# A first stage with part of the modulation sum and twelve value copies on VectorE, and seven buffers ahead of the transposes

**Trace summary.** How to read it: one execution, slowest core, us unless ns; L and a number is a source line. 1 busy time by engine, 2 the same in 40 slices (tenths; PEclk the granted TensorE clock), 3 DMA queues, 4 the chain that set the end, 5 groups by cost and what they waited for, 6 DMA issues and landing times.

```text
span 871.0 us, 12421 instructions; the slowest of 8 cores (865.8 to 871.0 us)
## 1 busy us (share of the span) xinstructions
PE 745.6 (86%) x3552; PEld 263.4 (30%) x3552; DVE 598.1 (69%) x914; ACT 672.7 (77%) x820; POOL 92.5 (11%) x94
## 2 busy tenths in 40 slices
PE   0850898999999999999998999999999778879877
PEld 0320333333333322323323322322222223334332
DVE  6167754366565667776787878878776566788885
ACT  1014784999999999999998999999999992455542
POOL 2030100000010001001010001001000001332331
PEclk9995899999999999999999999999999988989999
DMA  7999353200040005224243125224213231345534
GB/s 207 317 247 170 49 83 63 37 7 13 14 84 8 13 16 103 64 87 87 83 134 55 55 69 116 56 52 89 81 38 110 77 117 49 92 150 170 156 86 169
DMA packets 85249, 79.98 MB, mean 92 GB/s; under 512 B 63296, under 2 KB 71488, under 8 KB 85184
## 3 DMA queue, kind: packets, MB, share of 16 engines
q1 hardware_dynamic: 59024, 46.16, 19.5%
q0 software_dynamic: 26160, 33.04, 16.7%
HBM read 60.31 MB, written 8.39 MB: 79 GB/s over the span
## 4 chain that ended last, share of the span: by engine, by line
PE 61%; DVE 13%; ACT 8%; DMA 7%; issue 6%; SPq 2%; DVEq 1%; ACTq 1%; POOL 0%; POOLq 0%
PE PS L838 24%; PE PS L828 15%; PE PS L858 11%; ACT pr L440 4%; DMA wst<-wmod 3%; DMA x2T<-yr 3%; PE PS L868 3%; DVE x L718 2%; DVE hr L751 2%; DVE hr L748 2%; ACT jkb L455 2%; PE PS L972 2%; PE PS L879 2%; PE PS L776 2%; SPq L221 1%
## 5 line engine op out<-in xcount | busy, mean ns | idle before, releaser
L440 ACT ACTIVATE pr<-PS,negB 128x1024 bf16<-128x1024 f32 x512 | 528.1, 1122 | 18.2 <-PE PS L829 16.6
L838 PE MATMUL PS<-pr,vt 128*128 128x512 bf16 x1024 | 256.6, 384 | 0.3 <-DVE nq L639 0.2
L838 PEld LDWEIGHTS PS<-pr,vt 128*128 128x128 bf16 x1024 | 87.3, 98 | 153.7 <-issue 78.8
L858 PE MATMUL PS<-x2T,wqk 128*128 128x512 bf16 x464 | 128.8, 380 | 0.6 <-DVE vt L627 0.6
L591 DVE RECIPROCAL rt<-rt 128x256 f32<-128x256 f32 x64 | 111.6, 1745 | 0.3
L584 DVE COPY ot<-PS 64x512 f32<-64x512 f32 x64 | 44.1, 689 | 97.6 <-PE PS L838 96.8
L828 PE MATMUL PS<-q_st,k_st 64*128 64x512 bf16 x256 | 77.2, 381 | 14.6 <-ACT pr L440 13.5
L828 PE MATMUL PS<-q_sw,k_sw 64*128 64x512 bf16 x256 | 76.8, 380 | 7.5 <-ACT pr L440 7.5
L829 PE MATMUL PS<-q_sw,k_sw 64*128 64x512 bf16 x256 | 77.7, 383 | 0.0
L829 PE MATMUL PS<-q_st,k_st 64*128 64x512 bf16 x256 | 77.1, 381 | 0.0
L972 PE MATMUL PS<-wtf,qT 128*128 128x512 bf16 x256 | 61.8, 399 | 16.9 <-DVE x L725 16.9
(11 more groups left out here) (118 smaller groups left out, 767.8 us busy)
## 6 DMA issues: line engine op xcount, KB each, us to landing
wst<-wmod POOLq DMA_DIRECT2D x32, 512.0 KB, 4.1
wst<-wmod SPq DMA_DIRECT2D x16, 512.0 KB, 21.7
xr<-x SPq DMA_DIRECT2D x16, 512.0 KB, 3.4
out<-x SPq DMA_DIRECT2D x16, 512.0 KB, 3.4
xt<-x SPq DMA_DIRECT2D x8, 512.0 KB, 13.0
xt<-x POOLq DMA_DIRECT2D x8, 512.0 KB, 8.9
q_sw<-q_st SPq DMA_DIRECT2D x64, 64.0 KB, 2.0
wos<-wo POOLq DMA_DIRECT2D x8, 512.0 KB, 4.9
```

The lines of the kernel that those rows point to most:

```text
L440: a.activation(pr[:, s % 7, :], bank2(2 * (s % 3)), AF.Exp, bias=negB[:, 4 * (p % 2) + qb:4 * (p % 2) + qb + 1], scale=0.125).then_inc(s_e ...
L838: ins = t.matmul(PS[:, 6, :], vt[:, j + 8 * h, p % 4, m], pr[:, s % 7, c], start=(j == 0 and h == 0), stop=(j == 7 and h == 1))
L858: ins = t.matmul(PS[:, 7, :], wqk[:, up % 2, w, k, :], x2T[:, k, ub * 512:(ub + 1) * 512], start=(k == 0), stop=(k == 7))
```

**Old kernel.**

| what | value |
|---|---|
| median of 3 runs | 870.75 us (869.96 to 871.32) |
| profiled execution, its own time | 872.75 us |
| span of its slowest core | 871.0 us (cores 865.8 to 871.0) |
| TensorE matmul busy | 745.6 us (86%) |
| ScalarE busy | 672.7 us (77%) |
| VectorE busy | 598.1 us (69%) |
| mean granted TensorE clock | 0.963 to 0.966 of full speed |

**Computes.**

```python
mod = (silu(c) @ wmod).reshape(8, 6, 1, -1)
sa, ca, ga, sb, cb, gb = (mod[:, i] for i in range(6))
h = layernorm(x) * (1 + ca) + sa
h2 = layernorm(h) * ln_gamma + ln_beta
q, k, v = h2 @ Wq, h2 @ Wk, h2 @ Wv        # 16 heads of 64
x = x + ga * (softmax(q k^T / 8) v @ Wo)
h = layernorm(x) * (1 + cb) + sb
x = x + gb * (ternary_linear(quantise(h)) + bias)
```

**Modification.** Of the eight tiles of wmod that make sa, VectorE sums the first four, each times its column of silu(c), into `acc`, and TensorE adds the partition sum of `acc` with one more pair of matmuls. The loads of wqk and of the last eight tiles of x start after the eighth accumulation; the two halves of wv start after the second and the sixth row tile yr. yr has seven buffers instead of three. Two groups are taken ahead in the first iteration, and the statistics are split and moved within the iterations, as are the scalings. Value copies 8 to 19, those of the second and third block, are VectorE's in iterations 5 to 7.

```diff
-    yr = sb("yr", [128, 3, D], BF16, 176)
+    acc = sb("acc", [128, D], F32, 164)
+    yr = [sb(f"yr{i}", [128, D], BF16, (176, 178, 180, 140, 142, 156, 158)[i]) for i in range(7)]
-    AHEAD = {0: (0,), 1: (1,), 2: (2,), 3: (3,), 4: (4, 5), 5: (6,), 6: (7,)}
+    AHEAD = {0: (0, 1), 1: (2,), 2: (3,), 3: (4,), 4: (5,), 5: (6,), 6: (7,)}
...
             # GpSimd
-            g.wait_ge(s_acc, 10)
+            g.wait_ge(s_acc, 8)
             load_qk(0)
             for i in range(8, NT):
-                if i == 12:
-                    g.wait_ge(s_acc, 16)
                 g.dma_start(xt[i][:, :], x_h[i * 128:(i + 1) * 128, :]).then_inc(d_x[i], 16)
+            g.wait_ge(s_y, 2)
             g.dma_start(wv[:, :, :], ...).then_inc(d_v[0], 16)
+            g.wait_ge(s_y, 6)
             g.dma_start(wv2[:, :, :], ...).then_inc(d_v[1], 16)
-            g.wait_ge(s_y, 6)
...
             # ScalarE
-            a.wait_ge(s_acc, 16)
+            a.wait_ge(s_acc, 13)
             a.activation(sa[:, :], bank2(2), AF.Copy).then_inc(s_sa, 1)
-                if it + 4 < 8:
-                    root1(it + 4)
+                if 2 <= it < 6:
+                    root1(it + 2)
-                if it in (3, 4, 5, 6):
+                if it in (3, 4):
                     for n in range(4 * (it - 3), 4 * (it - 3) + 4):
                         value_out(n)
-                if it == 7:
-                    for n in range(16, 20):
-                        value_out(n)
...
             # VectorE
             for g in range(4):
-                stats(g)
+                stats(g, 0)
+                stats(g, 1)
+
+            for k in range(4):
+                v.wait_ge(d_w[8 + k], 16)
+                if k == 0:
+                    v.tensor_scalar(acc[:, :], wst[8][:, :], sc[:, 0:1], None, ALU.mult
+                                    ).then_inc(s_sm, 1)
+                else:
+                    v.wait_ge(s_sm, k)
+                    v.scalar_tensor_tensor(acc[:, :], wst[8 + k][:, :], sc[:, k:k + 1], acc[:, :],
+                                           ALU.mult, ALU.add).then_inc(s_sm, 1)
             v.wait_ge(s_ca, 1)
             for g in range(4):
                 scale(g)
...
             # in the iterations: stats before, scale after the squares, both for it + 4, become
+                if it == 1:
+                    stats(4, 1)
+                elif it in (0, 2, 3, 4):
+                    stats((4, 0, 5, 6, 7)[it], 0)
                 if it < 8:
                     v.wait_ge(s_r2, it + 1)
...
                 if it in (2, 4, 6):
                     b = (it - 2) // 2
                     gain(b, slice(b * 512, b * 512 + 512), True)
+                if it in (2, 3, 4):
+                    stats(it + 3, 1)
+                if 1 <= it < 5:
+                    scale(it + 3)
+                if it in (5, 6, 7):
+                    vt = (vt0, vt1, vt0)[it - 5]
+                    for i in range(8 if it == 7 else 4, 12 if it == 7 else 8):
+                        n = 4 * (it - 3) + i % 4
+                        v.wait_ge(s_vp, n + 1)
+                        v.tensor_copy(
+                            vt[:, i, :, :].rearrange("p a (t c) -> p a t c", c=64)[:, :, 0:3:2, :],
+                            PS[:, 2 + n % 4, :].rearrange("p (a t c) -> p a t c", t=2, c=64)
+                        ).then_inc(s_vd, 1)
                 if it == 7:
                     gain(3, slice(1536, 1792), False)
...
             # TensorE
-            for n in range(16):
+            for n in (*range(8), *range(12, 16)):
...
+            t.wait_ge(s_sm, 4)
+            for c in range(2):
+                ins = t.matmul(PS[:, 2 + c, :], onesf[:, :], acc[:, c * 512:(c + 1) * 512],
+                               start=False, stop=True)
+            ins.then_inc(s_acc, 1)
```

More of the change, by code:

```diff
@@ L151, in build_nc @@
     d_x = [sem(f"d_x{i}") for i in range(NT)]
-    d_t = [sem(f"d_t{i}") for i in range(3)]
+    d_t = [sem(f"d_t{i}") for i in range(7)]
     d_qk = [sem(f"d_qk{i}") for i in range(2)]
@@ L164, in build_nc @@
     s_e, s_const, s_one, s_acc = sem("e"), sem("const"), sem("one"), sem("acc")
-    s_scb, s_ca, s_sa = sem("scb"), sem("ca"), sem("sa")
+    s_scb, s_sm, s_ca, s_sa = sem("scb"), sem("sm"), sem("ca"), sem("sa")
     s_v1, s_r1, s_t, s_h = sem("v1"), sem("r1"), sem("t"), sem("h")
@@ L168, in build_nc @@
     s_x2, s_kqp, s_kqe = sem("x2"), sem("kqp"), sem("kqe")
-    s_vp, s_ve, s_vl = sem("vp"), sem("ve"), sem("vl")
+    s_vp, s_ve, s_vd, s_vl = sem("vp"), sem("ve"), sem("vd"), sem("vl")
     s_sqr, s_np, s_nm, s_g, s_gs, s_nb = (sem("sqr"), sem("np"), sem("nm"), sem("g"),
@@ L224, in _ @@
                 sy.wait_ge(s_y, i + 1)
-                sy.dma_start_transpose(x2T[:, :, i * 128:(i + 1) * 128], yr[:, i % 3, :]
-                                       ).then_inc(d_t[i % 3], 16)
+                sy.dma_start_transpose(x2T[:, :, i * 128:(i + 1) * 128], yr[i % 7][:, :]
+                                       ).then_inc(d_t[i % 7], 16)
             def swap_q(n, qb):
@@ L364, in value_out @@
             def value_out(n):
-                b = n // 8
-                vt, i = ((vt0, vt1)[n // 4 % 2], 4 * b + n % 4) if n < 16 else (vt0, n - 8)
+                vt, i = (vt0, vt1)[n // 4], n % 4
                 if n == 4:
@@ L409, in _ @@
                     for i in (2 * it, 2 * it + 1):
-                        if i >= 3:
-                            a.wait_ge(d_t[i % 3], 16 * (i // 3))
-                        a.activation(yr[:, i % 3, :], xt[i][:, :], AF.Identity,
+                        if i >= 7:
+                            a.wait_ge(d_t[i % 7], 16 * (i // 7))
+                        a.activation(yr[i % 7][:, :], xt[i][:, :], AF.Identity,
                                      bias=nm2[:, i:i + 1], scale=r2[:, i:i + 1]).then_inc(s_y, 1)
-                if it in (3, 4, 5, 6):
+                if it in (3, 4):
                     for n in range(4 * (it - 3), 4 * (it - 3) + 4):
-                        value_out(n)
-                if it == 7:
-                    for n in range(16, 20):
                         value_out(n)
@@ L491, in _, with stats @@
             ins.then_inc(s_scb, 1)
[L493 to L500, removed]
+            def stats(g, part):
+                i = 2 * g + part
+                v.wait_ge(d_x[i], 16)
+                for c in range(2):
+                    v.bn_stats(bst[:, i % 4, c, :], xt[i][:, c * 512:(c + 1) * 512])
+                if part == 1:
+                    v.drain()
+                    v.bn_aggr(mv1[:, 2 * g, :], bst[:, 2 * g % 4, :, :])
+                    v.bn_aggr(mv1[:, 2 * g + 1, :], bst[:, 2 * g % 4 + 1, :, :]).then_inc(s_v1, 1)
             def scale(g):
@@ L510, in gain @@
                 for i in range(c.start // 128, c.stop // 128):
-                    v.wait_ge(d_t[i % 3], 16 * (i // 3 + 1))
+                    v.wait_ge(d_t[i % 7], 16 * (i // 7 + 1))
                 for k in range(FC):
@@ L532, in _ @@
                                                ).then_inc(s_h, 1)
-                if it + 4 < 8:
-                    stats(it + 4)
                 if it < 8:
@@ L542, in _ @@
                                            ALU.mult, ALU.subtract).then_inc(s_v2, 1)
-                if it + 4 < 8:
-                    scale(it + 4)
+                if it == 1:
+                    stats(4, 1)
+                elif it in (0, 2, 3, 4):
+                    stats((4, 0, 5, 6, 7)[it], 0)
                 if it < 8:
@@ L765, in _ @@
                                    wst[n % 12][:, c * 512:(c + 1) * 512],
-                                   start=(n % 8 == 0), stop=(n % 8 == 7))
+                                   start=(n % 8 == 0 or n == 12), stop=(n == 7))
                 ins.then_inc(s_acc, 1)
+            t.wait_ge(s_sm, 4)
+            for c in range(2):
+                ins = t.matmul(PS[:, 2 + c, :], onesf[:, :], acc[:, c * 512:(c + 1) * 512],
+                               start=False, stop=True)
+            ins.then_inc(s_acc, 1)
             t.wait_ge(s_ca, 1)
@@ L793, in _ @@
                     for i in range(4):
-                        if b > 0:
-                            t.wait_ge(s_ve, 8 * b - 3 + i)
+                        if b == 1:
+                            t.wait_ge(s_ve, 5 + i)
+                        elif b == 2:
+                            t.wait_ge(s_vd, 5 + i)
                         value_unit(4 * b + i, 0, 2 + i)
                 else:
-                    t.wait_ge(s_ve, 20)
+                    t.wait_ge(s_vd, 12)
                     value_unit(12, 0, 4)
@@ L809, in _ @@
                     for i in range(4):
-                        t.wait_ge(s_ve, 8 * b + 1 + i)
+                        if b == 0:
+                            t.wait_ge(s_ve, 1 + i)
+                        else:
+                            t.wait_ge(s_vd, 1 + i)
                         value_unit(4 * b + i, 1, 2 + i)
```

**Estimate beforehand.** The first stage was taken to end as early as TensorE's first block starts, plus a last 3.17 us gap. First gain 7 us sooner, fourth gain 136 against 143.5: net 7.5 us, giving 863.5 us, between 860 and 869.5.

**Outcome.** Change in run time: +1.6%.

The changed kernel takes 882.9 us (882.2 to 889.6, four runs) where the kernel before takes 871.0 us in the same comparison. The ratio, formed over the runs and not from the two medians, is 1.0156, with a 95% interval of 1.0107 to 1.0206. It is slower by some 12 us; 863.5 us had been forecast.

What follows compares the result with a forecast made beforehand.

Steps and rivals of the forecast that it cites:

- At the head: First stage: VectorE's four rows of the sum put the end of scaling near 60 us against 58.5, about 1.5 us lost.
- the end of the first gain: First stage: without ScalarE's wait for a buffer, the first gain ends near 83.5 us instead of 90.5, 7 us sooner.
- the reordered VectorE work ... fits between the blocks: First stage: twelve copies on VectorE, 8.3 us, fit between the blocks, except the last four.
- the last four copies stand ahead of the fourth gain: Before the fourth block: copies at about 131 us precede the fourth gain, which ends near 136 us against 143.5.
- attention behind it keeps its pace: After the first stage: attention runs as before, so all of the net 7.5 us should reach the end.
- The way named for the other side: First stage: transposes queue behind wv, VectorE waits for value units, fourth gain passes 143.5 us: 874 us; slower had 0.09.

**Why the prediction was wrong.**

The main cause of the 12 us is the new order of VectorE's work. With nothing but that order put into the kernel before, it took 879.1 us against 871.2. In several of the kernels some cores got less than TensorE's full clock for part of the time, so the parts are compared by the median span of the cores that did not. By these the loss is 10.5 us (877.4 against 866.9). The head, transfers and buffers, alone with the old order, gave back 2.9 us (864.0). The new order on top of them cost 9.5 us (873.5), of which some 3.4 to 4.4 are a collision of the first gain with GpSimd's fill of the value buffer vt1, measured in the changed kernel by moving the fill. The copies cost 3.9 us on top of that. Each of these differences is good to some 2 or 3 us.

1. At the head, where VectorE takes over four tiles of the modulation sum, the prediction lost 1.5 us. It gained 0.9: the first normalisation started at 57.63 us instead of 58.50, as VectorE had its partial sum done before 44.6 us and its scaling done at 54.3, not at 60. This is a small miss on the safe side.

2. It put the end of the first gain, which releases TensorE, at 83.5 us instead of 90.5. The wait of ScalarE for a buffer did vanish, but the gain ended at 87.0: it began at 81.95, after 4.80 us of waiting for a transpose (those of this stretch took 4.1 to 11.1 us to land, beside the loads of wv), and took 5.03 us instead of 2.67. The fill of vt1 ran from 81.04 for 3.53 us. The fill waits for the sixth row tile and the gain for the transposes of the first four, and the change made them coincide. With the fill two tiles later the gain took 2.67 to 3.07 us. Of the 7 us forecast, 3.4 came on the slowest core and 1.7 by the median of the eight.

3. The step that failed: "the reordered VectorE work ... fits between the blocks". It was added up as busy time, and for nothing but the copies. Where the work stands in VectorE's program is what counted. Before, all statistics and scaling up to group 6 were done when the first gain began. In the changed kernel VectorE stood idle for 4.80 us ahead of that gain with six statistics and four scalings, some 9 us, still to do behind it, and the next two groups were then normalised one at a time (from 91.04 and 102.43 us), where before two had been done together (from 98.97 us). The second block's lead shrank to 1.6 us, and the third was 5.8 us late; by the medians of the eight cores the second had no lead and the third was 4.9 us late. With only the order changed, the first two blocks stand 22.6 to 23.0 us apart instead of 20.2 to 21.8, and the next two 23.7 to 24.9 us instead of 18.0 to 20.2. Which part of the order does it, the place of statistics and scaling or the number of groups taken ahead, stays open. On core 0 of the changed kernel 5.03 us of wait for a transpose stood ahead of the third gain; on the other seven it was 0.7 to 4.4 us, before 0.6 to 2.7.

4. That the last four copies stand ahead of the fourth gain was foreseen, but the sum put the fourth gain's end near 136 us by a lead that did not exist; the block behind it started at 153.5. (The sum also rose from 7 us to 7.5 without a step for the rest.) The mechanism was right: TensorE waits 4.93 us for 0.69 us of copy and 4.18 of gain. Put alone into the kernel before, the copies widen the last spacing by 1.8 us and leave the kernel's time unchanged (ratio 1.0003); in the changed kernel, where they also push the last row tiles back, they cost 3.9 us.

5. That attention behind it keeps its pace was right in this profile: 718.9 us against 720.4. The way named for the other side, transposes behind the loads of wv and copies delaying the fourth gain, with 874 us, was part of the truth and too small; it left out the order.

The kernel with the new head and the old order, with the copies on ScalarE, shows what was left of the gain: its full-clock cores took 864.0 us against 866.9 before, 2.9 us where 7.5 were forecast, so the head's share was mis-sized too. Even that was not the kernel's time, which was 881.8 us, because some cores got 0.81 of TensorE's clock for some 120 us, which the prediction had not considered. And it hung on the fill: with wv loaded early again, the first gain lay beside the fill on every core, and full-clock cores took 869.5 us, 2.8 more than before.

**What to carry to other kernels.**

Work that an in-order engine does while it must wait anyway costs nothing there, and the same work behind the wait can land on the path: before reordering, list what fills each wait, and keep it ahead of the instruction that waits. When a start is moved, look for what else is released by the same event; here a fill on GpSimd met the VectorE operation that it stalled. Judge a multi-core kernel by the granted clock of each core as well as by its span: here cores at a lower clock took 15 us longer, twice the gain that was forecast.

**What the runs showed of the hardware.**

A fill by GpSimd of 3.5 us stalls bf16 `tensor_scalar` on VectorE: eight of them took 2.67 us in the kernel before and 5.03 to 6.90 us beside the fill. The line's record in after (duration ns min/median/max) shows one instruction of 2775 ns; it began at 81.95 us and so ended with the fill, at 84.6:

```profile
L510 DVE TENSOR_SCALAR x2T<-x2T,gcol,bcol x40: 335/399/2775, 81.9 to 153.0; 128x512 bf16<-128x512 bf16 x24, 128x256 bf16<-128x256 bf16 x16
```

In the kernel before the same fill lay beside f32 `scalar_tensor_tensor` with two tensor inputs, whose 1.28 us did not change:

```profile
90.33 1.28 DVE L530 SCALAR_TENSOR_TENSOR xt<-xt,r,sa 128x1024 f32<-128x1024 f32 x1
90.47 3.51 POOL L310 MEMSET vt<- 128x4096 bf16 x1 [28.89 <-ACT yr L412]
91.53 1.28 DVE L530 SCALAR_TENSOR_TENSOR xt<-xt,r,sa 128x1024 f32<-128x1024 f32 x1
```

The Trainium skill, "SBUF — State Buffer", section "SBUF: two separate sides", says that VectorE in a two-port mode and GpSimd lock a shared pair of ports against each other for a whole instruction, and that an operation with two SBUF inputs is held only by a GpSimd operation that reads SBUF. The trace agrees with both halves, as far as it goes: the fill reads nothing, and which mode `tensor_scalar` was in no run shows.

TensorE's clock has a state between its two levels. Where nothing disturbs it, it is granted 0.50 (1.2 GHz) up to the first matmuls of the stage and then 1.00 (2.4 GHz). In the kernels with the late loads of wv, two to six cores of most runs had a lower mean clock, 0.93 to 0.95, always in neighbouring pairs (such as 0 and 1, or 6 and 7). In the traces such cores went to 0.81 instead at about 86 to 94 us, stayed there until 214 to 216 us and then got 1.00, while the matmuls went on. Such cores took 15 us longer (879.0 against 864.0 us in the kernel with the old order). The Trainium skill, "TensorE: Matmul & The Clock Gate", section "Seeing it yourself", knows a third state of 13/16, or 81.2%, set by a limit on current that holds a whole die while dense matmuls last on several cores. The value agrees; here it took pairs, and it ended while the load went on. What sets it off stays open: the late loads, TensorE's earlier start and the chip all differed between the kernel that always had it and the one that never did. Open is also why the changed kernel itself showed it in only one of its four runs.
